# Mixture-of-experts stage of a two-layer network: another PSUM bank for the block transpositions, the shared layer's outputs computed earlier, one-hots in wide instructions

### What is the reference?

```python
def _L1_ffn_ref(x, ln1_g, ln1_b, Wr, codebook, W1, b1, W2, b2, Ws1, bs1, Ws2, bs2, ffln_g, ffln_b, Wf1, bf1, Wf2, bf2):
    import jax, jax.numpy as jnp
    import numpy as np
    D, E, DR, K, DFF, DSH = (128, 64, 64, 2, 512, 256)
    TEMP = 0.7
    SHARED_SCALE = 0.25
    EPS = 1e-05

    def _ln(x, g, b):
        m = jnp.mean(x, axis=-1, keepdims=True)
        v = jnp.mean(jnp.square(x - m), axis=-1, keepdims=True)
        return (x - m) * jax.lax.rsqrt(v + EPS) * g + b
    B, S, _ = x.shape
    T = B * S
    h = _ln(x, ln1_g, ln1_b).reshape(T, D)
    r = h @ Wr
    logits = r @ codebook.T / TEMP
    probs = jax.nn.softmax(logits, axis=-1)
    vals, idx = jax.lax.top_k(probs, K)
    w = vals / jnp.sum(vals, axis=-1, keepdims=True)
    combine = jnp.zeros((T, E), x.dtype).at[jnp.arange(T)[:, None], idx].set(w)
    eh = jax.nn.silu(jnp.einsum('td,edf->tef', h, W1) + b1)
    eo = jnp.einsum('tef,efd->ted', eh, W2) + b2
    moe = jnp.einsum('te,ted->td', combine, eo)
    shared = (jax.nn.silu(h @ Ws1 + bs1) @ Ws2 + bs2) * SHARED_SCALE
    hmoe = (moe + shared).reshape(B, S, D)
    f = _ln(hmoe, ffln_g, ffln_b)
    f = jax.nn.silu(f @ Wf1 + bf1) @ Wf2 + bf2
    return x + hmoe + f
```

```python
h = _L0_tok_ref(x, L0_tok_W1_w, L0_tok_W1_b, L0_tok_W1_sw, L0_tok_W1_sb, L0_tok_W2_w, L0_tok_W2_b, L0_tok_W2_sw, L0_tok_W2_sb, L0_tok_W3_w, L0_tok_W3_b, L0_tok_eps_in1, L0_tok_eps_out1, L0_tok_eps_in2, L0_tok_eps_out2)
h = jnp.concatenate([jnp.broadcast_to(cls_tok, (h.shape[0], 1, h.shape[2])), h], axis=1)
h = h + _L0_attn_ref(_layernorm(h, axis=-1), L0_attn_W_angle, L0_attn_b_angle, L0_attn_W_decay, L0_attn_b_decay, L0_attn_W_input, L0_attn_b_input)
h = h + _L0_ffn_ref(_layernorm(h, axis=-1), L0_ffn_Wg, L0_ffn_W1, L0_ffn_b1, L0_ffn_W2, L0_ffn_b2)
h = h + _L1_attn_ref(_layernorm(h, axis=-1), L1_attn_Lambda_real, L1_attn_Lambda_imag, L1_attn_B_real, L1_attn_B_imag, L1_attn_C_real, L1_attn_C_imag, L1_attn_log_dt, L1_attn_D)
h = h + _L1_ffn_ref(_layernorm(h, axis=-1), L1_ffn_ln1_g, L1_ffn_ln1_b, L1_ffn_Wr, L1_ffn_codebook, L1_ffn_W1, L1_ffn_b1, L1_ffn_W2, L1_ffn_b2, L1_ffn_Ws1, L1_ffn_bs1, L1_ffn_Ws2, L1_ffn_bs2, L1_ffn_ffln_g, L1_ffn_ffln_b, L1_ffn_Wf1, L1_ffn_bf1, L1_ffn_Wf2, L1_ffn_bf2)
return h
```

### Which lines change?

It does the following:

- The transposition of chunk c goes to PSUM bank 4 + (c-1) mod 4 in place of 4 + c mod 4. In the unrolled part TensorE then waits, ahead of it, for the output of block b-4 to have left PSUM, where it waited for block b-3.
- The one-hots of the first table are made by a handful of VectorE instructions over all 18 groups of positions, where each group had two instructions of its own. Those of the second table are made likewise, ahead of the first block, and ScalarE multiplies them by the row numbers (18 instructions); before, they were made in the first six blocks. The second table is computed at block 2, not at block 7.
- The shared expert's second product runs right behind the first table's matmuls, and ScalarE copies it out of PSUM. Its bias is added to the experts' second bias ahead of time. At the end only the experts' bias is multiplied, and VectorE adds the stored part.
- The weight loads of blocks 4 to 7 wait until the first chunk has been gathered.
- Outputs of blocks 8 to 13 go to a second buffer, so that ScalarE does not wait for scatters there.
- Half of the loads of the scattered rows are issued from ScalarE's queue. The Newton steps of the last normalisation use two instructions in place of one for each group, and the number of warming matmuls changes in two places.

```diff
@@ -34,7 +34,8 @@
 PEEL = 2
-TABLE_AT = 7
+TABLE_AT = 2
+PARTS = 3
 RING = 4
@@ -167,7 +168,7 @@
 s1_ps s1s cmbs cmb_ps cmb_sb sh_ps tabs_in blk_ps blks tab_ps tabs ids slt_rd
-ohps tabp_ps tabp
+ohps tabp_ps tabp sh_sb
 w_in0 w_in1 w_in2 w_in3 w_in4 w_in5 w_in6 w_in7
@@ -296,7 +297,8 @@
         ohQ = ohQf.bitcast(F16).rearrange("p (j a) -> p j a", j=NJ)
-        slot = sb("slot", [128, 4, NJ])
+        slot = sb("slot", [128, 3, NJ])
+        slotb, idb = sb("slotb", [128, 2, NJ], F16), sb("idb", [128, NJ], F16)
         iot16 = sb("iot16", [128, 128], F16)
@@ -309,6 +311,7 @@
         ring = ring + [last_slot]
+        ysb2, = carve(R4[:, NG * D:], [[U, D]])
         xg, = carve(R4[:, 2 * NI * D:], [[NCH, D]])
@@ -403,6 +406,8 @@
             for j in range(U):
+                if j == U // 2:
+                    sp.wait_ge(s["g_in0"], 16)
                 load(j, slice(j, j + 1))
@@ -425,10 +430,9 @@
             for c, (lo, hi) in enumerate(TAIL):
-                for k in range(2):
-                    for g, end, r in even(lo, hi):
-                        src = yrow_dram[k * N + 128 * g:k * N + 128 * (end - 1) + r].rearrange("(g p) d -> p g d", p=r)
-                        sp.dma_start(yl[0:r, k * NG + g:k * NG + end, :], src).then_inc(s[f"yl_in{c}"], 16)
+                for g, end, r in even(lo, hi):
+                    src = yrow_dram[128 * g:128 * (end - 1) + r].rearrange("(g p) d -> p g d", p=r)
+                    sp.dma_start(yl[0:r, g:end, :], src).then_inc(s[f"yl_in{c}"], 16)
             result = out.rearrange("b t d -> (b t) d")
@@ -734,22 +738,23 @@
                 r = rows(j % NG)
-                pe.wait_ge(s["tabs_in"], j + 1)
+                if j % (NJ // PARTS) == 0:
+                    pe.wait_ge(s["tabs_in"], j // (NJ // PARTS) + 1)
                 last = mm(PS[:, 6, 0:NCH], ohA[0:r, j, :], ohB[0:r, j, 0:NCH], start=j == 0, stop=j == NJ - 1)
             last.then_inc(s["tab_ps"], 1)
-            keep_warm(1, 7)
-
-            def shared_out(g):
-
+            for g in range(NG):
                 for c in range(2):
-                    mm(PS[0:rows(g), g // 4, (g % 4) * 128:(g % 4 + 1) * 128], s1[:, c, gc(g)], ws2[:, c, :],
-                       start=g % 4 == 0 and c == 0, stop=False, skip_group_check=True)
+                    last = mm(PS[0:rows(g), g // 4, (g % 4) * 128:(g % 4 + 1) * 128], s1[:, c, gc(g)], ws2[:, c, :],
+                              start=c == 0, stop=c == 1)
+                if g % 4 == 3 or g == NG - 1:
+                    last.then_inc(s["sh_ps"], 1)
+            keep_warm(3, 3)
...
                 pe.wait_ge(s[f"g_in{c % RING}"], 16 * (c // RING + 1))
-                tr(PS[:, 4 + c % RING, 0:n], xg[0:n, c, :], ident[0:n, 0:n]).then_inc(s["t_ps"], 1)
+                tr(PS[:, 4 + (c - 1) % RING, 0:n], xg[0:n, c, :], ident[0:n, 0:n]).then_inc(s["t_ps"], 1)
@@ -770,15 +775,16 @@
             pe.wait_ge(s["slt_rd"], 2)
+            pe.wait_ge(s["sh_sb"], 3)
             turn(0)
             for b in range(PEEL * U):
-                if b >= RING - 1:
-                    pe.wait_ge(s["ysbs"], b + 2)
+                if b >= RING:
+                    pe.wait_ge(s["ysbs"], b + 1)
                 if b == TABLE_AT:
-                    pe.wait_ge(s["ohps"], NJ)
+                    pe.wait_ge(s["ohps"], 2)
                     for j in range(NJ):
                         r = rows(j % NG)
-                        last = mm(PS[:, 4 + (b + 1) % RING, 256:256 + NCOL], ohP[0:r, j, :], ohQ[0:r, j, :], start=j == 0, stop=j == NJ - 1)
+                        last = mm(PS[:, 4 + b % RING, 256:256 + NCOL], ohP[0:r, j, :], ohQ[0:r, j, :], start=j == 0, stop=j == NJ - 1)
                     last.then_inc(s["tabp_ps"], 1)
@@ -812,19 +818,17 @@
             for g in range(NG):
-                shared_out(g)
-            for g in range(NG):
                 if g % 4 == 0:
...
                 last = mm(PS[0:rows(g), g // 4, (g % 4) * 128:(g % 4 + 1) * 128], cmbT[0:E1, gc(g)], b2all[:, :],
-                          start=False, stop=g % 4 == 3 or g == NG - 1, skip_group_check=True)
+                          start=True, stop=True)
                 if g % 4 == 3 or g == NG - 1:
...
-            keep_warm(7, 10)
+            keep_warm(7, 16)
@@ -1026,13 +1030,25 @@
+            act.wait_ge(s["x_out"], 16)
+            for g in range(3):
+                lo, hi = 4 * g, min(4 * g + 4, NG)
+                r = rows(hi - 1)
+                act.wait_ge(s["sh_ps"], g + 1)
+                nc.scalar.activation(base2[0:r, lo:hi, :], PS[0:r, g, 0:(hi - lo) * D].rearrange("p (b d) -> p b d", d=D),
+                                     ACT.Copy).then_inc(s["sh_sb"], 1)
+            act.wait_ge(s["ohps"], 1)
+            for j in range(NJ):
+                last = nc.scalar.activation(ohQ[:, j, :], ohQ[:, j, :], ACT.Copy, scale=signed[:, j:j + 1])
+            last.then_inc(s["ohps"], 1)
+
             act.wait_ge(s["blks"], 4)
...
-            def leave(j):
-
-                nc.scalar.activation(ysb[:, j, :], PS[:, 4 + j % RING, 128:256], ACT.Copy).then_inc(s["ysbs"], 1)
+            def leave(j, to):
+
+                nc.scalar.activation(to[:, j, :], PS[:, 4 + j % RING, 128:256], ACT.Copy).then_inc(s["ysbs"], 1)
@@ -1045,9 +1061,7 @@
                     act.wait_ge(s["y_ps"], b - 1 + U)
-                    if b - 2 >= U:
-                        act.wait_ge(s[f"yr_out{(b - 2) % RING}"], 16 * ((b - 2 - U) // RING + 1))
-                    leave((b - 2) % U)
+                    leave((b - 2) % U, ysb if b - 2 < U else ysb2)
             with act.Fori(PEEL, act_trips) as it:
@@ -1056,16 +1070,25 @@
                     nc.scalar.activation(ixs[:, k:k + 1], tabp[:, bass.ds(it * U + (j - 2), 1)], ACT.Copy)
-                    leave(k)
+                    leave(k, ysb)
             for k in (U - 2, U - 1):
...
                 nc.scalar.activation(ixs[:, k:k + 1], tabp[:, bass.ds(act_trips * U + (k - U), 1)], ACT.Copy)
-                leave(k)
+                leave(k, ysb)
             for g in range(3):
...
                 nc.scalar.activation(cmbT[0:E1, part], PS[0:E1, (4, 5, 3)[g], 0:part.stop - part.start], ACT.Copy).then_inc(s["cmb_sb"], 1)
+
+            act.wait_ge(s["cmbs"], 1)
+            for q in range(RING):
+                act.wait_ge(s[f"yr_out{q}"], act_trips * (16 * U // RING))
+                act.sem_inc(s["sp_rd"], 1)
+            for c, (lo, hi) in enumerate(TAIL):
+                for g, end, r in even(lo, hi):
+                    src = yrow_dram[N + 128 * g:N + 128 * (end - 1) + r].rearrange("(g p) d -> p g d", p=r)
+                    act.dma_start(yl[0:r, NG + g:NG + end, :], src).then_inc(s[f"yl_in{c}"], 16)
@@ -1345,6 +1368,7 @@
             v.tensor_scalar(tri_dn[:, :], cst[0:E1, C_TRI:C_TRI + E1], -1.0, None, ALU.mult)
+            v.tensor_tensor(b2all, b2all, bs2[0:E1, :], ALU.add)
             v.tensor_scalar(tri_cap[:, :], cst[0:E1, C_TRI:C_TRI + E1], float(CAP), None, ALU.mult).then_inc(s["bfc"], 1)
@@ -1396,20 +1420,23 @@
                 link(v.tensor_scalar(slot[:, 2, :], slot[:, 1, :], MAGIC, -MAGIC, ALU.add, ALU.add))
-                link(v.scalar_tensor_tensor(slot[:, 3, :], slot[:, 2, :], -float(CAP), slot[:, 0, :], ALU.mult, ALU.add))
-
-            def one_hot(j, row, block, n, ident_of):
-
-                v.tensor_scalar(row[:, j, :], iot16[:, :], slot[:, 3, j:j + 1], None, ALU.is_equal)
-                return v.tensor_scalar(block[:, j, 0:n], iot16[:, 0:n], slot[:, 2, j:j + 1], ident_of[:, j:j + 1], ALU.is_equal, ALU.mult)
+                v.tensor_copy(slotb[:, 1, :], slot[:, 2, :])
+                link(v.scalar_tensor_tensor(slotb[:, 0, :], slot[:, 2, :], -float(CAP), slot[:, 0, :], ALU.mult, ALU.add))
...
             dve.wait_ge(s["ids"], 1)
-            for j in range(NJ):
-                one_hot(j, ohA, ohB, NCH, token).then_inc(s["tabs_in"], 1)
+            v.tensor_tensor(ohB[:, :, 0:NCH], spread(iot16[:, 0:NCH], 1, NJ), spread(slotb[:, 1, :], 2, NCH), ALU.is_equal)
+            link(v.tensor_copy(idb[:, :], token))
+            v.tensor_tensor(ohB[:, :, 0:NCH], ohB[:, :, 0:NCH], spread(idb[:, :], 2, NCH), ALU.mult)
+            for q_ in range(PARTS):
+                part = slice(q_ * NJ // PARTS, (q_ + 1) * NJ // PARTS)
+                v.tensor_tensor(ohA[:, part, :], spread(iot16[:, :], 1, NJ // PARTS), spread(slotb[:, 0, part], 2, CAP), ALU.is_equal)\
+                    .then_inc(s["tabs_in"], 1)
             dve.wait_ge(s["tab_ps"], 1)
...
             places(2)
+            v.tensor_tensor(ohP, spread(iot16[:, :], 1, NJ), spread(slotb[:, 0, :], 2, CAP), ALU.is_equal)
+            v.tensor_tensor(ohQ, spread(iot16[:, 0:NCOL], 1, NJ), spread(slotb[:, 1, :], 2, NCOL), ALU.is_equal).then_inc(s["ohps"], 1)
@@ -1418,7 +1445,7 @@
                 dve.wait_ge(s["t_ps"], c + 1)
-                v.tensor_scalar(xTs[:, 128 * c:128 * c + n], PS[:, 4 + c % RING, 0:n], col(G1), col(B1), ALU.mult, ALU.add)\
```

(24 more changed lines are left out.)

### What did one profiled run look like?

How to read it: one execution, slowest core, us unless ns; L and a number is a source line. 1 busy time by engine, 2 the same in 40 slices (tenths; PEclk the granted TensorE clock), 3 DMA queues, 4 the chain that set the end, 5 groups by cost and what they waited for, 6 DMA issues and landing times.

```text
span 321.5 us, 5589 instructions
## 1 busy us (share of the span) xinstructions
PE 267.8 (83%) x1681; PEld 223.4 (69%) x1683; DVE 183.5 (57%) x528; ACT 121.7 (38%) x300; POOL 129.0 (40%) x146
## 2 busy tenths in 40 slices
PE   8959586839999999959767667767999999998886
PEld 8747464729878744736547456557999999896765
DVE  2795995288594446888938543443343434308970
ACT  4344747523651621522002211221545454521662
POOL 0660114999920000580277307223555555530110
PEclk9989869957999999995578996999999999999999
DMA  7910000000000000114883544344899989113011
GB/s 279 395 38 0 1 0 0 2 0 0 0 2 0 2 0 1 33 45 127 309 332 113 164 130 139 129 138 142 269 311 305 316 301 307 55 42 106 0 36 33
DMA packets 17502, 37.00 MB, mean 115 GB/s; under 512 B 2879, under 2 KB 9414, under 8 KB 17226
## 3 DMA queue, kind: packets, MB, share of 16 engines
q1 hardware_dynamic: 14826, 33.52, 30.8%
q0 software_dynamic: 2080, 2.15, 2.3%
q10 hardware_dynamic: 576, 1.07, 1.0%
HBM read 34.06 MB, written 4.74 MB: 121 GB/s over the span
## 4 chain that ended last, share of the span: by engine, by line
PE 50%; DVE 30%; ACT 7%; issue 7%; DMA 4%; ACTq 0%; POOL 0%; DVEq 0%; POOLq 0%
PE PS L758 14%; PE PS L765 11%; PE PS L447 3%; DVE R L1427 3%; DMA ssm<-in_ssm 3%; DVE kern L1269 2%; DMA R<-moe_rows,tabd 2%; DVE R L1499 2%; PE PS L752 1%; DVE nw L1524 1%; DVE R L1404 1%; ACT R L1039 1%; PE PS L745 1%; PE PS L637 1%; DVE R L1403 1%
## 5 line engine op out<-in xcount | busy, mean ns | idle before, releaser
L1039 ACT ACTIVATE R<-R 128x512 f32<-128x512 f32 x48 | 30.2, 629 | 86.6 <-DVE R L1427 86.6
L758 PE MATMUL PS<-R 128*128 x384 | 55.4, 290 | 6.8 <-issue 6.8
L1427 DVE TENSOR_TENSOR R<-PS,b1blk 128x512 f32<-128x512 f32 x48 | 33.2, 691 | 45.6 <-PE PS L758 44.7
L758 PEld LDWEIGHTS PS<-R 128*128 128x128 f32 x384 | 49.8, 203 | 9.6 <-issue 9.6
L765 PE MATMUL PS<-R 128*128 128x128 f32 x384 | 52.2, 281 | 0.6 <-ACT R L1039 0.6
L765 PEld LDWEIGHTS PS<-R 128*128 128x128 f32 x384 | 48.1, 197 | 0.8 <-ACT R L1039 0.8
L1659 POOL DMA_INDIRECT moe_out_rows<-R,ixs x32 | 31.4, 981 | 25.6 <-ACT R L1035 23.8
L447 PE MATMUL PS<-cst 128*128 128x256 f32 x98 | 29.2, 451 | 0.0
L1659 POOL DMA_INDIRECT moe_out_rows<-R,tabp x16 | 15.8, 991 | 32.4 <-ACT R L1035 19.9
L1654 POOL DMA_INDIRECT R<-moe_rows,tabd x17 | 17.1, 1007 | 20.3 <-DVE tabd L1411 15.0
L447 PEld LDWEIGHTS PS<-cst 128*128 128x128 f32 x98 | 22.0, 230 | 4.5 <-issue 0.7
(11 more groups left out here) (342 smaller groups left out, 533.5 us busy)
## 6 DMA issues: line engine op xcount, KB each, us to landing
R<-in_experts_w SPq DMA_DIRECT2D x48, 512.0 KB, 4.6
R<-in_L_ffn_W SPq DMA_DIRECT2D x2, 1024.0 KB, 11.8
R<-in_patches SPq DMA_DIRECT2D x2, 512.0 KB, 6.8
R<-moe_out_rows SPq DMA_DIRECT2D x8, 128.0 KB, 2.4
cst<-in_constants SPq DMA_DIRECT2D x1, 725.0 KB, 8.9
moe_rows<-R SPq DMA_DIRECT2D x1, 520.0 KB
residual_rows<-R SPq DMA_DIRECT2D x1, 520.0 KB
R<-in_tok_weights ACTq DMA_DIRECT2D x1, 512.0 KB, 4.0
```

Source lines behind the costliest of these rows:

```text
L758: last = mm(PS[:, j % RING, c * CAP:(c + 1) * CAP], ring[j][:, c * 128:(c + 1) * 128], xTs[:, bass.ds(begin, CAP)], start=True, stop=True)
L1039: nc.scalar.activation(hs[:, j % RING, :], hpre[:, j % RING, :], ACT.Silu).then_inc(s["hss"], 1)
L1427: v.tensor_tensor(hpre[:, j % RING, :].rearrange("p (c q) -> p c q", c=4), PS[:, j % RING, :].rearrange("p (c q) -> p c q", c=4), bias, AL ...
```

### How fast was the old version?

| | us |
|---|---|
| median of 3 runs (lowest to highest) | 323.98 (322.84 to 324.9) |
| time of the profiled execution | 324.06 |
| span of its profile | 321.5 |
| TensorE matmuls busy | 267.8 (83%) |
| VectorE busy | 183.5 (57%) |
| GpSimd busy | 129.0 (40%) |
| ScalarE busy | 121.7 (38%) |

### What was expected?

It took the unrolled blocks to be bound by a chain of waits through a shared PSUM bank, not by TensorE. Sum: 324.0 - 19 (blocks) - 1 (block 0) - 2 (end) = 302 us; 303 us likeliest, 298 to 312 in 8 of 10 cases.

### What happened to the run time?

The edit saved 7.3% of the run time.

The changed kernel takes 299.57 us (median of 4 runs, 299.01 to 302.12), against 323.8 us for the kernel before; the ratio is 0.927, 95% interval 0.922 to 0.932. A second set of runs beside the kernel before gave 0.925 (0.921 to 0.929). The ratios leave out two slow runs, one of the changed kernel (305.5 us) and one of the kernel before (329.5 us), each over 1.5% above the fastest run of its kernel.

The account below looks back on a forecast made before the run.

Parts of the forecast that it names:

- The main cause, as predicted: the bank: Sixteen unrolled blocks: each waits through a shared bank for the block just ahead, 3.57 us each; one bank older frees them.
- 19 us for the blocks: Sixteen unrolled blocks: 57.2 us become 38 us, at 2.3 us a block plus 1 us for the slow first.
- block 0 about 1 us earlier: Ahead of the unrolled blocks: the first block starts about 1 us earlier, despite the second table's one-hots before it.
- the gather ahead of it: Ahead of block 0: a few wide one-hot instructions replace 36 small ones, so the gather starts some 2 us earlier.
- The cost of the second table's one-hots: Ahead of block 0: all one-hots of the second table now stand there and cost nearly 5 us of VectorE.
- some 2 us left of the gain at the end: Last stage: 4.38 us of shared-layer matmuls leave the path, but late loads of scattered rows leave some 2 us.
- The rival: Unrolled blocks: gathers, not the bank, pace them; block 0 5 us later, 2 us back at the end, 327 us; slower: 0.04.

### Why was the prediction right, and where its terms were off?

The prediction gave 303 us (298 to 312); measured were 299.6 us, 24 us below the time before.

**The main cause, as predicted: the bank.** In the sixteen unrolled blocks the transposition of the next block shared a PSUM bank with an output that ScalarE moves out only behind the silu of the block just ahead, so the blocks ran one after another. In the bank of an output one block older, that wait falls behind work which TensorE has anyway. (Transposition and output lie in different columns of the bank; the wait is the kernel's own, and no run leaves it out.) The sixteen blocks went from 57.2 to 32.5 us. With everything else of the change kept and only the bank put back they took 56.8 us again, and the kernel 321.1 us. With the bank alone changed in the kernel before they took 33.4 and 33.9 us, and the kernel 302.4 us in timed rounds. The same two kernels rule out two other causes. One-hots and scatter waits in the blocks did not pace them: with the bank alone changed they stayed, and with the bank put back they were gone. Nor did the clock: the blocks took 33.9 us at a granted clock of 0.92 with the bank alone, and 56.8 us at 0.91 with it put back.

**A term too small: 19 us for the blocks.** It came out as 24.6 us. The prediction took 2.3 us a block and 1 us for a slow first one. TensorE-bound blocks take 1.89 us: the transposition, 0.30 us by itself, adds only 0.11 us to the chain between matmuls. Blocks 2 to 15 took 27.5 us, 1.97 us each, where 2.3 us make 32.2 us; that is most of the difference. The first two blocks have no second product behind them, which a sum of 16 equal blocks leaves out, but with the second table they took 5.0 us all the same.

**A term with the right sign within its stage: block 0 about 1 us earlier.** From the routing's slot sums on, it starts 2.2 us earlier (17.0 us against 19.2 us), and the gather ahead of it 2.5 us earlier (8.9 us against 11.4 us), where some 2 us were forecast. From the start of the span it comes 1.2 us later in the profiled execution (167.46 against 166.23), for a reason given below. The cost of the second table's one-hots ahead of it was read well: nearly 5 us forecast, 4.36 us measured, and they are what block 0 waits for.

**The step that failed: some 2 us left of the gain at the end.** The prediction took the 4.38 us of the shared product off the path and let the late loads of the scattered rows take back about half. But the first combination starts only 0.24 us earlier, because the loads came later too. The last scatter takes 3.39 us to land in the changed kernel and 2.1 us before, and the loads wait for it: they are issued 7.2 to 7.3 us behind the start of the last outputs in all four executions with the product ahead of the blocks, and 6.0 us in all four with it behind them. Had they been issued at 6.04 us and landed in 3.07 us, the combination would have started some 1.5 us earlier (an estimate from these rows); the 1.3 us by which they slipped took nearly all of it. With the product, its copy out of PSUM and the warming matmuls put back where they were before, the loads were back at 6.0 us, and the kernel took 299.9 us, no different. So the move delays the scatter; by what is open. In the four executions in which it is late, VectorE's three additions run beside it and it lands 0.6 to 0.7 us behind the last of them; in the others VectorE is idle then. That these additions hold it up was not tried.

From there on the changed kernel lost time besides: 42.5 and 41.0 us from the last outputs to the end in two executions, against 40.3 us before. In both, the first products of the last stage ran partly at the lower clock (granted 0.51 and 0.72), after TensorE had idled but for one transposition since its warming matmuls. Five more warming matmuls brought the clock to 1.00 there and the kernel to 297.8 us, about 2 us below the changed kernel on the same chip. Idle time alone does not tell when the clock falls, though: with the bank put back TensorE idled 2.7 us at the same place and its first product took 2.0 us, and with the shared product put back it idled 1.5 us and took 2.6 us, where the kernel before idled 1.5 us too and took 2.0 us. What decides between these is open.

**A loss that the prediction did not see.** The slot sums begin 147.9 to 150.5 us from the start in the five executions with the other parts of the change, and 146.1 to 147.0 us in the three without them. Part of it is plain: one VectorE addition of 0.28 us (the two biases) ahead of the routing. Most of the rest is in the first 13 us, in the load of the state-space parameters. In the chains of waits of before and of after:

```profile
2.10 8.32 DMA ssm<-in_ssm
```

```profile
2.14 10.36 DMA ssm<-in_ssm
```

It lands at 10.1 to 10.4 us in the executions without the other parts, and at 11.5 to 12.5 us with them. In the traces compared, its issue stands some 0.02 us behind that of the 725 KB of constants in the changed kernel and 0.03 us ahead of it before. That the order of these two issues costs the 1 to 2 us is an argument, not shown; it was not tried. Another 1.1 us of the 3.4 us in the profiled execution arise between 25 and 80 us from the start; there the kernel before and the one with the bank alone, whose code agrees in that stretch, differ by as much.

**The rival** in which the gathers pace the blocks (327 us) did not come about: no gather stands in the chain of the sixteen blocks with the change.

So the gain is the bank's. The sum of the prediction came near by luck in part: in the profiled executions the blocks gave 5.6 us more than forecast, and the later start (3.4 us) and the end (2.2 us lost where 2 us were to be won) took it back. What the other parts won ahead of block 0 (2.2 us) they nearly gave back in the initial load and at the end; with the bank alone the ratio is 0.932 (0.927 to 0.937), with the whole change 0.927 (0.922 to 0.932), which these runs do not separate. The weight loads held back, the second output buffer, the loads on ScalarE's queue and the Newton steps were not tried one by one.

### What carries over to other kernels?

Where stages share rotating PSUM banks, write down for each reuse which older output must have left, and behind which instruction of the in-order engine it leaves: one bank further can turn a serial chain into a pipeline (3.57 to 2.03 us for a block here). Before moving work off an engine's path, add up the transfers that run beside it to where they land, and look afterwards whether they still land there; 4.4 us of matmuls were worth 0.24 us here, as a scatter landed 1.3 us later. When work leaves TensorE, look at the granted clock of what follows.

### What was not expected of the hardware?

GpSimd's third gather took 3.14 us, and the fourth 1.42 us, where most others take 1.00 us. Both ran into VectorE's two wide one-hot instructions, and both ended 0.87 us after one of them: 165.33 against 164.46, and 167.05 against 166.18. The same two gathers took 3.14 us and 1.41 to 1.42 us in all five executions with these instructions, and 0.99 to 1.00 us in the three without them; that the overlap is the cause was not tested by moving the one-hots alone. The Trainium skill, SBUF — State Buffer, section "Who interferes with whom", says that a VectorE instruction with two inputs in SBUF contends with a GpSimd instruction that reads SBUF; the one-hots have two such inputs and a gather reads its indices there, so the trace agrees, with 3.14 us against 1.00 us. The same section tells of a probe in which such VectorE instructions did not hold up DMAs from GpSimd; for these indirect ones the measurement here is otherwise. In the changed kernel the delay is off the path.
